# The last text step's up projection moved ahead of the first joint sequence's second scores

## The diff under test

All three pieces of the last text step's up projection (mlp_up) are issued together ahead of the scores of sequence 0's second half, where before the first stood ahead of them, the second right behind them, and the third ahead of sequence 1's second scores. Their three gelus and the table load that goes back to the exponentials move from behind sequence 1's first half to ahead of sequence 0's second exponentials. The projections of pair 1 (queries and values, second half, then keys, first half) and their copies are reordered against the transposes of sequence 0's tiles 4 to 7, which now come in one piece behind them.

```diff
--- before.py
+++ after.py
@@ -755,11 +755,13 @@
             j_prob_T(0, 0, 1, 2)
             j_queries_and_values(1, 0, 4)
             j_prob_T(0, 3)
+            for c in range(3):
+                gelu(STEPS - 1, c)
+            a.activation(table[:], ones_row[0:1, 0:1], ACT.Exp)
+            j_queries_and_values(1, 1, 4)
             j_prob(0, 4, 5, 6, 7)
-            j_prob_T(0, 4, 5)
-            j_queries_and_values(1, 1, 4)
-            j_prob_T(0, 6, 7)
             j_keys(1, 0, 4)
+            j_prob_T(0, 4, 5, 6, 7)
             j_prob(1, 0)
             j_weighed(0)
             j_prob(1, 1)
@@ -771,9 +773,6 @@
             j_prob_T(1, 2)
             j_values(1, 2, 4)
             j_prob_T(1, 3)
-            for c in range(3):
-                gelu(STEPS - 1, c)
-            a.activation(table[:], ones_row[0:1, 0:1], ACT.Exp)
             j_prob(1, 4, 5, 6, 7)
             j_prob_T(1, 4, 5, 6, 7)
             for p in range(1, PAIRS):
@@ -1662,21 +1661,20 @@
             j_transpose_probs(0, 2)
             j_project(1, 0, 4, False)
             j_transpose_probs(0, 3)
-            mlp_up(STEPS - 1, 0)
+            for c in range(3):
+                mlp_up(STEPS - 1, c)
 
             j_scores(0, 1)
-            mlp_up(STEPS - 1, 1)
-            j_transpose_probs(0, 4, 5)
             pe.wait_ge(j_qv, 3)
             j_project(1, 1, 4, False)
-            j_transpose_probs(0, 6, 7)
             pe.wait_ge(j_qv, 4)
             j_project(1, 0, 4, True)
+            j_transpose_probs(0, 4, 5, 6, 7)
 
             j_scores(1, 0)
             pe.wait_ge(j_k, 3)
             j_weigh(0)
-            pe.wait_ge(s_z[1], STEPS)
+            pe.wait_ge(s_gelu[2], STEPS)
             j_project(1, 1, 6, True)
             pe.wait_ge(j_ot, 1)
             j_turn_values(1, 0, 4)
@@ -1688,8 +1686,6 @@
             j_turn_values(1, 2, 4)
             j_transpose_probs(1, 3)
 
-            pe.wait_ge(j_va, third(1, 1))
-            mlp_up(STEPS - 1, 2)
             j_scores(1, 1)
             pe.wait_ge(j_va, third(1, 2))
             pe.wait_ge(s_gelu[1], STEPS)
```

## The program it belongs to

```python
def _L0_txt_ref(...):            # 4 layers, text only, B=8, S=128, 192 wide
    for l in range(4):
        q, k, v = heads(h @ Wq[l] + bq[l]), heads(h @ Wk[l] + bk[l]), heads(h @ Wv[l] + bv[l])
        a = band_attention(q, k, v, mask)
        h = layer_norm(h + a @ Wo[l] + bo[l], ln1_s[l], ln1_b[l])
        f = jax.nn.gelu(h @ W1[l] + b1[l], approximate=False)    # up: 192 -> 768
        h = layer_norm(h + f @ W2[l] + b2[l], ln2_s[l], ln2_b[l])
    return h

def reference(x, x_txt, ...):
    h = _L0_tok_ref(x, ...)                                      # 36 image tokens
    h = jnp.concatenate([h, _L0_txt_ref(x_txt, ...)], axis=1)    # 164 tokens
    h = h + _L0_attn_ref(_layernorm(h), ...)                     # joint attention, 12 heads
    h = h + _L0_ffn_ref(_layernorm(h), ...)                      # joint MLP
    return h
```

## The kernel as it stood

| | before |
|---|---|
| median of 3 runs | 610.55 us (602.11 to 616.09) |
| profiled execution: time, span | 602.78 us, 600.9 us |
| mean granted TensorE clock | 0.986 of full |
| lowest slice of 40 (15 us each) by granted clock | 0.7 |
| TensorE busy (matmul) | 568.3 us, 95% |
| TensorE weight load | 499.6 us, 83% |
| VectorE busy | 378.8 us, 63% |
| ScalarE busy | 350.3 us, 58% |
| GpSimd busy | 176.1 us, 29% |

### Its profile

The page is one execution under the profiler, slowest core; times in us unless marked ns, Lnnn a source line. Parts: engine busy times, 40 slices in busy tenths (PEclk is TensorE's granted clock), DMA queues, the critical chain, the costliest instruction groups (busy, mean ns, idle before and its releaser), DMA issues. The chain is left out here.

```text
span 600.9 us, 16690 instructions
## 1 busy us (share of the span) xinstructions
PE 568.3 (95%) x6399; PEld 499.6 (83%) x6399; DVE 378.8 (63%) x926; ACT 350.3 (58%) x731; POOL 176.1 (29%) x237
## 2 busy tenths in 40 slices
PE   5889999999999999999999999888988999998997
PEld 5668888888898898898898898778877888887886
DVE  6846876786686776776677777745437436446431
ACT  1335755755756647647647557535785665674841
POOL 5722443443443344344334434501000000000000
PEclk9989999999999999999999999999997999998999
DMA  6960010001102002202002100000000000000000
GB/s 103 263 139 1 2 16 15 0 15 54 52 3 27 0 10 59 52 0 30 0 10 59 39 13 1 1 3 3 4 2 1 3 4 19 2 4 17 3 14 21
DMA packets 36054, 16.00 MB, mean 27 GB/s; under 512 B 24975, under 2 KB 35173, under 8 KB 36010
## 3 DMA queue, kind: packets, MB, share of 16 engines
q1 hardware_dynamic: 35626, 14.59, 10.8%
q0 software_dynamic: 384, 0.79, 0.7%
HBM read 14.37 MB, written 1.01 MB: 26 GB/s over the span
## 5 line engine op out<-in xcount | busy, mean ns | idle before, releaser
L423 POOL TENSOR_TENSOR ps<-ps,mx 128x512 f32<-128x512 f32 x96 | 100.0, 1042 | 173.8 <-DVE mx L869 173.8
L866 DVE TENSOR_TENSOR ps<-banks_s,mask 128x512 f32<-128x512 f32 x96 | 65.5, 682 | 43.2 <-PE banks_s L1322 43.2
L1394 PE MATMUL banks_m<-h1T,w 97*128 97x256 f32 (+1 forms) x384 | 91.4, 379 | 0.9 <-DVE h1T L944 0.8
L561 ACT ACTIVATE pT<-banks_s 128x512 f32<-128x512 f32 x96 | 54.0, 596 | 47.5 <-PE banks_s L1331 47.5
L1394 PEld LDWEIGHTS banks_m<-h1T,w 97*128 97x128 f32 (+1 forms) x384 | 70.0, 189 | 10.3 <-DVE h1T L944 1.0
L652 ACT ACTIVATE ps<-banks_s,jmx 82x164 f32<-82x164 f32 x192 | 58.1, 396 | 33.9 <-DVE jmx L1054 33.9
L555 ACT ACTIVATE ps<-ps 128x512 f32<-128x512 f32 x96 | 60.0, 627 | 21.5 <-POOL ps L423 21.5
L1404 PE MATMUL banks_m<-w,f 128*128 128x192 f32 x384 | 68.9, 330 | 0.0
L869 DVE TENSOR_REDUCE mx<-ps 128x4 f32<-128x512 f32 x96 | 65.9, 686 | 3.3
L1404 PEld LDWEIGHTS banks_m<-w,f 128*128 128x128 f32 x384 | 61.6, 190 | 4.7 <-issue 4.6
L1054 DVE TENSOR_REDUCE jmx<-banks_s 82x3 f32<-82x492 f32 x64 | 38.4, 659 | 33.0 <-PE banks_s L1520 33.0
(11 more groups left out here) (217 smaller groups left out, 1021.4 us busy)
## 6 DMA issues: line engine op xcount, KB each, us to landing
w<-in_w SPq DMA_DIRECT2D x8, 576.0 KB, 4.1
ln<-in_ln SPq DMA_DIRECT2D x8, 192.0 KB, 3.0
jw<-in_jw SPq DMA_DIRECT2D x2, 576.0 KB
hid<-in_patches SPq DMA_DIRECT2D x1, 864.0 KB
out<-jout SPq DMA_DIRECT2D x8, 96.0 KB
wqk<-in_wqkv SPq DMA_DIRECT2D x8, 72.0 KB
wv<-in_wqkv SPq DMA_DIRECT2D x4, 144.0 KB
hid<-in_conv_w SPq DMA_DIRECT2D x1, 576.0 KB
```

What stands on the lines that cost most here:

```text
L423: g.tensor_tensor(ps[i][:], ps[i][:], m, ALU.subtract).then_inc(s_centred, 1)
L561: a.activation(pT[i][:].rearrange("p r t -> p (r t)"), turned_bank(i), ACT.Copy).then_inc(s_pT, 1)
L866: v.tensor_tensor(ps[i][:].rearrange("p (u j) t -> p u j t", u=2), score_bank(i).rearrange("p (u j t) -> p u j t", u=2, j=2), m, ALU.add). ...
L1394: i = t.matmul(up_at(y, c)[:, q * 2 * T:(q + 1) * 2 * T], w1[0:kdim(k), k, m * 128:(m + 1) * 128], h1T[0:kdim(k), k, :], start=(k == 0), s ...
```

## Expected

The prediction took TensorE, almost without pause in this stretch, to be stopped only by copies behind ScalarE. Its terms, -0.6 and +4.4, summed to about +4 us; it forecast 613 us, range 604 to 620.

## On the chip

Run time went up by 1.2%.

| | before | changed |
|---|---|---|
| median of 4 runs | 607.59 us (602.11 to 616.09) | 611.81 us (609.56 to 614.72) |
| ratio, 95% interval | | 1.0122 [1.0063, 1.018] |
| same kernel, later rounds | 607.96 us (11 runs) | 614.06 us (6 runs), ratio 1.0123 [1.0035, 1.0211] |
| profiled execution: time, span | 602.78, 600.9 us | 609.74, 606.8 us |
| mean granted TensorE clock | 0.986 | 0.978 |

The account below looks back on a forecast made before the run.

Parts of the forecast that it names:

- That the change removes no work and only makes TensorE wait on ScalarE's copies: Last text layer over first joint sequences: same matmuls, three gelus and two table loads, only moved; ScalarE's copies stop TensorE.
- That sequence 1's first scores come 5.1 us late, 3.1 of it new waiting: Sequence 1's first scores start near 434.2 instead of 429.15: 2.0 us from the up piece brought forward, 3.1 new waiting.
- That the second scores of sequence 1, without the third up piece as cover, wait for their copy, and that sequence 2 starts 3.8 us late: Sequence 1's second scores start near 444.0, 4.4 us late; 0.64 us waiting before input transposes goes; sequence 2 3.8 late.
- strongest case against the forecast: New TensorE pauses lower its granted clock; three more slices at 0.7 give 627 us; slower by over 2% had chance 0.09.
- sum of +4 us: Whole kernel: -0.6 us of waiting removed and +4.4 us of lateness, about +4 us, less than the spread of runs before.
- That nothing later gives the loss back: After sequence 2's start, some 3.8 us late: none is regained, since each sequence follows the last through the same banks.
- waiting term: Sequence 2's start, some 3.8 us late after TensorE's waits for ScalarE's copies.

## Afterwards

### Why the prediction was right in the sum, and which step missed

**That the change removes no work and only makes TensorE wait on ScalarE's copies: right.** The exponentials stand behind the projection's copy, the key copy and four copies stand behind them, and TensorE idles 0.70 us ahead of the key projection and 1.80 us ahead of sequence 1's first scores, where it idled for neither before.

**That sequence 1's first scores come 5.1 us late, 3.1 of it new waiting: right in kind, too large.** They come 14.79 us behind the first up piece, against 10.78: 4.0 us late, with 2.5 us of new waiting. Three up pieces in a row took 5.40 us, not three times 1.94, and the exponentials started 8.81 us behind the first piece, where the forecast had 9.5.

**That the second scores of sequence 1, without the third up piece as cover, wait for their copy, and that sequence 2 starts 3.8 us late: right in kind, and too large only by what the step before was.** The pause is 1.26 us. At full clock, with TensorE's pauses filled by dummy transposes, these scores started 3.4 us late (24.56 us behind the first up piece, against 21.19; forecast 4.4) and sequence 2's 2.6 us late (32.95 against 30.35).

**That the clock would cost something only in the strongest case against the forecast: this step missed.** The prediction kept the granted clock out of its sum of +4 us and named it as the way to over 2%. It belonged in the sum. The clock fell to 1.2 GHz behind the pause of 1.8 us in the profiled execution (for 10.2 us) and again in a second one (for 6.8 us), and the stretch from the first up piece to sequence 2's first scores took 37.02 and 35.93 us in place of the 32.95 that it takes at full clock: 3 to 4 us from the clock. Over the runs that the ratio is taken from, the withheld clock (span times the share of the clock not granted) rose from 8.2 to 14.8 us, and over all runs from 12.2 to 17.4 us. The case against, 627 us, asked for three more slices of 15 us at 0.7, 13.5 us withheld; the rise was half of that or less.

**That nothing later gives the loss back: it held.** From the first up piece to the end the changed kernel took 9.7 us longer in the profiled executions; 6.7 of it in the stretch to sequence 2, and 3.0 behind it, where the clock was 0.91 in the last 58 us. Whether that last fall follows from the change is open.

**The number, in part by luck.** 613 us within 604 to 620 was forecast, within 2%, about +4 us; measured were 611.81 us and, in later rounds, 614.06 us, ratio 1.0122, and between 4.2 and 6.1 us by the medians. A waiting term taken too large (3.8 for 2.6) and a clock term left out offset each other in part. The 613 also isn't its own sum: 4 us on the 610.55 us that it started from give 614.6, and the median before came down to 607.59 us with one run more.

**The main cause** of the 1.2% is that the change makes TensorE wait for ScalarE's copies, and that its granted clock is lower where it does. The waits cost 2.6 us at full clock by the time sequence 2 starts, and some 2 us over whole runs at equal clock. The clock costs the larger part: 3 to 4 us in the stretch in two profiled executions, and 6.6 us more withheld clock over the runs, worth 5.7 us. That the pauses bring the clock down is supported by the runs with dummy transposes in them: with all pauses filled the clock stayed up through the stretch, the withheld clock of the runs was 6.8 us, as low as before, and the kernel took 1.0036 [0.9978, 1.0093] of the time before, where the change took 1.0122; with only the longest filled it took 1.0111 [1.0029, 1.0193]. It isn't settled for the average run: a pause of 1.49 us put into the kernel before was followed by 6.8 us at half clock in the profile, but over all ten runs 11.0 us were withheld, against 12.2 before.

**Both halves of the change do it.** With only the projections and copies reordered, and up pieces and gelus left in place, TensorE idled 0.71 and 1.80 us as in the changed kernel, since the transposes' four copies then stand together behind the exponentials and the key copy. With only the up pieces and gelus moved, it idled 2.03 us behind sequence 0's second scores and 1.44 us ahead of sequence 1's, where the second and the third up piece had stood. At full clock either alone delays sequence 2 by some 2.6 us, as both together do, so taking back one of them alone would not win the waits back. The kernel with up pieces and gelus moved alone took 1.0222 [1.0145, 1.03] of the time before; for the reordering alone the runs are too few for a verdict on the time. How the loss divides between waiting and clock is known to some 2 us only.

### What to carry to other kernels

Independent matmuls in an almost full TensorE schedule are cover for the waits on other engines; doing them early all at once leaves those waits bare. A new pause of TensorE is to be priced as its own length and a share of low clock behind it: in each of six profiled executions with a pause of 1.4 to 2.0 us in this stretch, one such pause was followed by 3 to 10 us at half clock, within 2.4 us of its end. Not each was: behind a second pause of 1.44 us in one of them the clock stayed up. Where runs of one kernel spread by 2%, plot the span against the mean granted clock before believing a difference: 30 runs of the kernel before, with spans from 597 to 617 us, fell on one line with a scatter of 0.8 us, and the changed kernel's stood 2 us above it. A difference of that size isn't safe to read off as work: kernels that differ only by fillers stood 1 to 2 us apart.

### What the runs showed of the hardware that was not expected

A pause need not be long. In the kernel before with five unused copies put in on ScalarE, 1.49 us of idleness, in 13 us of which TensorE was busy for 11.29, was followed by 6.8 us at 1.2 GHz; the fall came 1.1 us behind the pause there, between 0.5 and 2.4 us behind it in four others, and at its very end in one. Nor is a pause always followed by it: the 0.49 and 0.56 us left over beside fillers were not, behind the changed kernel's pause of 1.26 us the clock stayed up for 10 us, and in its second profiled execution behind one of 1.44 us for 19 us. The low clock also comes without the change: the kernel before had 6.8 us of it from 458.9 us on, all the other executions have 3.4 to 17 us between 443 and 473 us, and in the second execution of the changed kernel TensorE was 27 us in a row at the lower clock, with matmuls in flight all the time:

```profile
560.00:588.00 28.00, 28.00 (x187) 25.67 (x180) 6.94 (x13) 12.98 (x32) 0.00 (x0) 0.51 0.01 1
```

The Trainium skill, page "TensorE: Matmul & The Clock Gate", Part 1, has activity release the throttle. The row above is against it as far as a busy column shows: 28.00 of 28.00 us busy at 0.51. A busy column counts a slow matmul for nearly twice as long (96 of them 3.51 us in place of 1.90), and what the monitor counted no run here shows.
